# Two-layer graph network: section one-hot, ring order and two weighed groups on DVE

## The chip, the cores and the metric

The kernel runs on one core of one Trainium2 chip. The metric is the device time in microseconds (us) of one execution. Engines: PE (TensorE), DVE (VectorE), ACT (ScalarE), POOL (GpSimd) and SP (SyncE, which only issues DMAs here). Before the change three timed runs gave 5452.59, 5456.64 and 5456.85 us, median 5456.64.

## The reference

There are 12500 nodes with 64 features, and 400000 edges sorted by destination. Layer 0 gathers, weighs and sums the normalised rows of the sources and multiplies the sums by a 64x64 matrix; layer 1 adds an edge product before a ReLU and has a small two-step perceptron behind the sums. Cut to what matters:

```
def L0(h, src, dst, edge_w, weight, b):
    degs = segment_sum(ones, dst);  norm = where(degs > 0, rsqrt(degs), 0)
    msg  = (h * norm)[src] * edge_w
    return (segment_sum(msg, dst) * norm) @ weight.T + b

def L1(h, src, dst, edge_attr, We, be, W1, b1, W2, b2):
    msg  = relu(h[src] + edge_attr @ We + be)
    return relu((h + segment_sum(msg, dst)) @ W1 + b1) @ W2 + b2

x = x + L0(relu(layernorm(x)), ...)
x = x + L1(relu(layernorm(x)), ...)
```

## The kernel before

The 400000 edges are 125 rounds of 3200 (25 tiles of 128). In layer 0, 104 rounds (NB) get their source rows from a table in SBUF by one-hot matmuls. The other 21 rounds are cut into 105 sections of 5 tiles, one section per iteration, whose rows POOL gathers from DRAM with 5 indirect DMAs. POOL also scatters the attributes of 3 sections per iteration, 15 indirect DMAs, into the order in which layer 1 will want them.

One table round goes through three iterations of `first_layer`. In iteration i round i is sorted: its edges are put into 98 cells of 128 nodes with 64 places each. DVE marks cells, ranks and places; PE counts cells and sorts, five `sort_values(i, s)`; ACT scales the cell marks by key and weight, `scale_cells(i, s)`, into a ring of 4 buffers, so that s = 4 has to wait until sort 0 has read its buffer; `mark_cells` of the next round waits for all five (`b_cast`). Round i-1 is turned (`turn_sorted`, `cell_rows`), stored by SP and spread back over all partitions in 7 broadcast DMAs (`spread_rows`), each waiting for the marking that frees its slot of `lo_rows`. Round i-2 is found and summed, in 7 groups (beats 0 to 6), g being the group:

- DVE `mark_rows(r, g)` makes the one-hot `lo_oh` (L1188, 0.69 us), one group ahead of the beat; at the end of iteration i it marks group 0 of round i-1.
- PE `find_rows(r, g)`, 28 matmuls at L1520, writes the found rows to PSUM.
- ACT `weigh_rows(r, g)`, 7 multiplications at L793, copies them to `found` times the edge weight.
- DVE `mark_nodes(r, g)` makes the one-hot of the destinations, a product of 784 elements recorded at L901, the helper `mul`.
- PE `sum_rows(r, g)`, 14 matmuls at L1531, adds up the round in PSUM, one beat behind the find. DVE `add_round` (128x112 at L901) adds the round to `agg` in the next iteration.

The section goes beside it: ACT stages its indices (`stage_next`, L730, beat 5, after `scale_cells(i, 4)`), POOL gathers (L617), DVE makes the one-hot (`mark_window` behind find 4, `weigh_window` behind `mark_places`), PE sums it at beat 4 (`window_sums`, L1484), DVE adds it (`add_section`). At beat 6, behind its weighing, ACT waits for the last scatters to land, stages the next indices (`stage_scatter`, L748) and itself issues the 3 loads of attributes (L750) for which POOL's next 15 scatters (L654) wait. Behind that stand ACT's `slot_weights` (L760) and `sorted_out` (L801), which PE's `turn_sorted` (L1511) waits for.

The order on each engine is the written order; an engine stops at each wait. Buffers are rings by g modulo their length: 4 for `lo_rows`, 3 for `lo_oh`, 2 for `found`, for its PSUM bank and for the node one-hots. `done_before(b, g, ring)` is the count of groups that has to be reached before group g of round b may overwrite its buffer. With a ring of 3 and 7 groups, group 0 follows group 6 in the same `lo_oh` buffer. On PE, at beat 5, find 5 and sum 4 come before `sort_values` 0 and 1, at beat 6 find 6 and sum 5 before 2 to 4, and then sum 6.

Layer 1 finds 62 rounds in the same manner (`mark_rows1`, `find_rows1`, `sum_rows1`, with the same `lo_oh` ring), and gathers the other 63.

Of the kernel before, what the change touches and what calls it, by code (L numbers as in the profile page):

```python
# [5 lines left out]
def gnn_preln_two_layers(nc, x, src, dst, edge_attr, edge_weight, w0, b0, we, be, w1, b1, w2, b2, out):  # L6
# [14 lines left out]
    N, D = x.shape  # L21
# [40 lines left out]
    RING = 4  # L62
    BEATS = NGRP
# [18 lines left out]
    with ctx:  # L82
# [129 lines left out]
        found = eamem[:, 0:2 * GT * D].rearrange("p (u m d) -> p u m d", u=2, m=GT)  # L212
# [5 lines left out]
        spare_start, at = part(m, at, SL)  # L218
        idx_f, rel_f, wgt_f = flat(idx[:, :, :], "r k"), flat(rel, "r k"), flat(wgt, "r k")
# [54 lines left out]
        def found_p(g):  # L274
            return ps[:, 1 + g % 2, 0:GT * D].rearrange("p (m d) -> p m d", d=D)
# [45 lines left out]
        b_kv = sem("b_kv")  # L321
# [93 lines left out]
        def _(sp):  # L415
# [69 lines left out]
            def spread_rows(r, g):  # L485
                wait(sp, b_hot, done_before(r, g, SLOTS))
                sp.dma_start(lo_rows[:, g % SLOTS, :], lo_dram[one(r), g * GW:(g + 1) * GW].rearrange("o e -> (o e)")
                             .partition_broadcast(P)).then_inc(b_lo_loaded[g % SLOTS], 16)
# [38 lines left out]
            def second_layer(i):  # L527
# [6 lines left out]
                for k in range(BEATS):  # L534
                    if within(i, 0, SL - 1):
                        u = k % SLOTS
                        sp.wait_ge(b_hot, done_before(NB + i, k, SLOTS))
# [5 lines left out]
                        wait(sp, c_tr, 2 * done_before(i, k, SLOTS))  # L543
# [141 lines left out]
        def _(act):  # L685
# [71 lines left out]
            def slot_weights(r):  # L757
                act.wait_ge(b_slot, r + 1)
                wait(act, b_msg, NGRP * r)
                nc.scalar.copy(slot_w, slot_kv[:, 1, :]).then_inc(b_weight, 1)  # L760
# [42 lines left out]
            def first_layer(i, late=False):  # L803
                sorts, turns, finds = within(i, 0, NB - 1), within(i, 1, NB), within(i, 2, NB + 1)
                for beat in range(BEATS):
# [11 lines left out]
                    if finds:  # L817
                        weigh_rows(i - 2, beat)
# [37 lines left out]
            def second_layer(i):  # L856
                finds = within(i, 0, SL - 1)
                for k in range(BEATS):
                    n = NGRP * i + k
                    if finds:  # L860
                        act.wait_ge(b_found, n + NGRP * NB + 1)
                        act.wait_ge(b_agg, done_before(NB + i, k, 2))
# [34 lines left out]
        def _(dve):  # L897
# [189 lines left out]
            def layer(L):  # L1087
# [95 lines left out]
                def mark_rows(r, g):  # L1183
# [3 lines left out]
                    wait(dve, b_found, done_before(r, g, 3))  # L1187
                    nc.vector.tensor_scalar(lo_oh[:, g % 3, :, :, :].rearrange("p m h q -> p (m h q)"), lo_rows[:, u, :],  # L1188
                                            lo_col[:, 0:1], None, ALU.is_equal).then_inc(b_hot, 1)

                def mark_nodes(r, g):
                    dve.wait_ge(b_d, r + 1)
                    wait(dve, b_agg, done_before(r, g, 2))
# [13 lines left out]
                def add_section(i, rounds_added):  # L1207
                    base = dve.value_load(meta_row[0:1, one(NB * SECTIONS + i)], min_val=0, max_val=N - 1)
# [3 lines left out]
                def first_layer(i, late=False):  # L1212
# [45 lines left out]
                    if gathers:  # L1258
                        weigh_window(i)
# [25 lines left out]
                def mark_rows1(r, k):  # L1285
# [3 lines left out]
                    dve.wait_ge(b_found, done_before(NB + r, k, 3))  # L1289
                    nc.vector.tensor_scalar(lo_oh[:, k % 3, :, :, :].rearrange("p m h q -> p (m h q)"), lo_rows[:, u, :],  # L1290
                                            lo_col[:, 0:1], None, ALU.is_equal).then_inc(b_hot, 1)

                def mark_nodes1(r, k):
                    dve.wait_ge(c_in, r + 1)
                    dve.wait_ge(b_agg, done_before(NB + r, k, 2))
# [128 lines left out]
        def _(pe):  # L1424
# [82 lines left out]
            def turn_sorted(r):  # L1507
                pe.wait_ge(b_evac, r + 1)
                wait(pe, b_lo, r)
                pe.sem_inc(turn, 1)  # L1510
                nc.tensor.transpose(turned, slot_kv[:, 0, :], ident[:, :]).then_inc(b_turned, 1)  # L1511

            def find_rows(r, g):
# [3 lines left out]
                wait(pe, b_msg, done_before(r, g, 2))  # L1517
                for n in range(GT):
                    for h in range(2):
                        last = nc.tensor.matmul(found_p(g)[h * POS:(h + 1) * POS, n, :], lo_oh[:, g % 3, n, h, :],  # L1520
# [3 lines left out]
            def sum_rows(r, g):  # L1524
                pe.wait_ge(b_msg, NGRP * r + g + 1)
# [3 lines left out]
                for n in range(GT):  # L1529
                    h = n % 2  # L1530
                    last = nc.tensor.matmul(round_p[h * D:(h + 1) * D, :], found[:, g % 2, n, :], slot_oh[:, g % 2, n, :],  # L1531
# [3 lines left out]
            def first_layer(i):  # L1535
                sorts, turns, finds = within(i, 0, NB - 1), within(i, 1, NB), within(i, 2, NB + 1)
                for beat in range(BEATS):
                    if finds:
                        find_rows(i - 2, beat)
                    if beat == 0 and turns:  # L1540
# [16 lines left out]
                if finds:  # L1557
                    sum_rows(i - 2, NGRP - 1)
# [13 lines left out]
            def find_rows1(i, k):  # L1572
                pe.wait_ge(c_ev, 2 * (NGRP * i + k) + 2)
                pe.wait_ge(b_msg, done_before(NB + i, k, 2))
                w = we_s[:, :, :].rearrange("p j d -> p (j d)")
                for n in range(GT):
# [7 lines left out]
                    for h in range(2):  # L1584
                        last = nc.tensor.matmul(found1_p(k)[h * POS:(h + 1) * POS, n, :], lo_oh[:, k % 3, n, h, :],  # L1585
# [3 lines left out]
            def sum_rows1(i, k):  # L1589
                pe.wait_ge(b_msg, NGRP * (i + NB) + k + 1)  # L1590
# [41 lines left out]
            for L in range(2):  # L1632
                if L == 0:
                    first_rounds(pe, first_layer)
                    pe.wait_ge(left_ready, 1)
# [94 lines left out]
```

## Time and profile before

| | |
|---|---|
| median of three runs | 5456.64 us |
| the profiled execution: its own time, its span | 5460.2 us, 5457.9 us |
| busy share of the span: PE, DVE, ACT, POOL | 80%, 67%, 61%, 70% |
| granted TensorE clock, mean of the span | 0.904 of full |

The page shows the span in 40 slices; a digit is the busy share of a slice in tenths. Layer 0 ends in slice 23, layer 1 follows:

```profile
PE   1277777777777777777777775999999999999999
DVE  8788778887877787777777764444444444444443
ACT  5488888888888888888888853333333333333332
POOL 4277777777777777777777747777777777777774
PEclk7688888888888888888888877999999999999999
```

A time after "idle before" is how long the engine stood idle ahead of an instruction, and the name behind the arrow is what ended that idle time.

### The profile page before, as it was taken

To read this page: it belongs to the slowest core of one execution; us is meant where nothing else is said; L and a number is where in the kernel's file an instruction comes from. 1 tells how busy PE (TensorE), PEld (TensorE's weight loads), DVE (VectorE), ACT (ScalarE), POOL (GpSimd) and SP (SyncE) were. 2 spreads that over 40 slices of the span, in tenths; PEclk is the share of its full clock that TensorE was granted. 3 is DMA by queue.
4 is the path that set the end of the run, shared out by engine and by line. 5 is a ranking of instruction groups with operands and counts; after the bars stand their busy time and mean duration, and the time that the engine had idled before them with its cause. 6 is when DMAs were issued, how large, how long until landed. Compare 5 with 4: busy or idle time off the path is not lost. (4 is left out here: it accounts for less than half of the span.)

```text
span 5457.9 us, 201433 instructions
## 1 busy us (share of the span) xinstructions
PE 4366.4 (80%) x71174; PEld 3655.4 (67%) x71174; DVE 3632.4 (67%) x6083; ACT 3334.8 (61%) x13887; POOL 3834.9 (70%) x3727
## 2 busy tenths in 40 slices
PE   1277777777777777777777775999999999999999
PEld 1266766777677767667776774777777777777775
DVE  8788778887877787777777764444444444444443
ACT  5488888888888888888888853333333333333332
POOL 4277777777777777777777747777777777777774
PEclk7688888888888888888888877999999999999999
DMA  1333333433343333222322224444444444444443
GB/s 65 128 109 108 111 101 111 108 110 102 109 110 105 108 92 79 77 79 79 82 77 80 77 82 112 113 111 111 113 108 111 111 113 111 111 113 109 109 111 81
DMA packets 530594, 550.73 MB, mean 101 GB/s; under 512 B 121200, under 2 KB 492048, under 8 KB 529527
## 3 DMA queue, kind: packets, MB, share of 16 engines
q1 hardware_dynamic: 369093, 430.11, 27.3%
q0 software_dynamic: 116800, 94.44, 9.0%
q10 hardware_dynamic: 44640, 25.42, 1.9%
q8 instruction: 32, 0.52, 0.0%
q14 instruction: 29, 0.24, 0.0%
HBM read 457.36 MB, written 92.22 MB: 101 GB/s over the span
## 5 line engine op out<-in xcount | busy, mean ns | idle before, releaser
L617 POOL DMA_INDIRECT g<-table,stage x2100 | 2062.5, 982 | 873.0 <-issue 593.2
L654 POOL DMA_INDIRECT slot_attributes<-g,stage_slot x1550 | 1669.0, 1077 | 554.7 <-issue 457.1
L783 ACT ACTIVATE xres<-xres,quad 128x98 f32<-128x98 bf16 x4160 | 1176.3, 432 | 98.1 <-PE ps L1502 97.7
L793 ACT ACTIVATE ea<-ps,rows 128x64 f32<-128x64 f32 x5096 | 1145.6, 367 | 91.5 <-PE ps L1520 89.2
L1520 PE MATMUL ps<-rows 128*64 128x64 f32 x20384 | 910.4, 243 | 186.0 <-DVE rows L1188 185.9
L1520 PEld LDWEIGHTS ps<-rows 128*64 128x64 f32 x20384 | 809.8, 153 | 233.3 <-DVE rows L1188 218.5
L863 ACT ACTIVATE relw<-ps 128x448 f32<-128x448 f32 x434 | 236.7, 545 | 1191.8 <-PE ps L1585 1054.9
L1531 PE MATMUL ps<-rel_b,ea 128*64 128x112 f32 x10192 | 832.7, 287 | 139.6 <-ACT ea L793 134.3
L1531 PEld LDWEIGHTS ps<-rel_b,ea 128*64 128x64 f32 x10192 | 684.8, 154 | 176.7 <-ACT ea L793 164.8
L1188 DVE TENSOR_SCALAR rows<-rows,lo_col 128x896 f32<-128x896 bf16 x728 | 499.3, 686 | 452.6 <-PE ps L1520 450.5
L901 DVE TENSOR_TENSOR rel_b<-ps,rows 128x784 f32<-128x784 f32 x728 | 704.9, 968 | 59.5 <-PE ps L1531 59.4
L1585 PEld LDWEIGHTS ps<-rows 128*64 128x64 f32 x12152 | 426.3, 138 | 242.7 <-issue 222.2
L1585 PE MATMUL ps<-rows 128*64 128x64 f32 x12152 | 546.5, 230 | 0.0
L1502 PE MATMUL ps<-xres 128*64 128x98 f32 x8320 | 525.4, 271 | 0.0
L1502 PEld LDWEIGHTS ps<-xres 128*64 128x64 f32 x8320 | 470.9, 151 | 0.0
L901 DVE TENSOR_TENSOR rel_b<-ps,relw 128x784 f32<-128x784 f32 x434 | 417.7, 962 | 74.1 <-PE ps L1596 72.8
L901 DVE TENSOR_TENSOR agg<-agg,ps 128x32 f32 (+1 forms) x586 | 124.1, 212 | 503.1 <-PE ps L1484 298.0
L901 DVE TENSOR_TENSOR msg<-ps,g 128x320 f32<-128x320 f32 x315 | 154.0, 489 | 425.5 <-PE ps L1477 424.5
L1596 PE MATMUL ps<-rel_b,relw 128*64 128x112 f32 x6076 | 432.4, 267 | 0.0
L1290 DVE TENSOR_SCALAR rows<-rows,lo_col 128x896 f32<-128x896 bf16 x434 | 320.0, 737 | 160.5 <-issue 87.3
L1596 PEld LDWEIGHTS ps<-rel_b,relw 128*64 128x64 f32 x6076 | 339.0, 137 | 77.2 <-issue 77.2
L1578 PE MATMUL ps<-we_s,relw 128*128 128x256 f32 x868 | 305.0, 433 | 46.9 <-ACT relw L854 46.9
(193 smaller groups left out, 6061.9 us busy)
## 6 DMA issues: line engine op xcount, KB each, us to landing
rows<-cell_rows SPq DMA_DIRECT2D x1162, 224.0 KB
slot_attributes<-g SPq DMA_DIRECT2D x62, 784.0 KB
relw<-slot_attributes SPq DMA_DIRECT2D x434, 112.0 KB
g<-table,stage POOLq DMA_INDIRECT x2100
ea<-in_edge_attr_dram SPq DMA_DIRECT2D x315, 80.0 KB
g<-in_edge_attr_dram ACTq DMA_DIRECT2D x310, 80.0 KB
slot_attributes<-g,stage_slot POOLq DMA_INDIRECT x1550
table<-rows SPq DMA_DIRECT2D x20, 312.5 KB
```

The source lines that it names most:

```text
L617: nc.gpsimd.indirect_dma_start(out=g[:, s, j, :], out_offset=None, in_=table_dram[L][:, :], in_offset=bass.IndirectOffsetOnAxis(ap=stage[: ...
L654: nc.gpsimd.indirect_dma_start(out=ea_dram[:, :], out_offset=bass.IndirectOffsetOnAxis(ap=stage_slot[:, c:c + 1], axis=0), in_=ea_out[:, u ...
L783: last = nc.scalar.mul(cells_kw[s % RING][:, j, v, :], cell_oh[:, k, :], kv_row[:, v, k:k + 1])
L793: last = nc.scalar.mul(found[:, g % 2, n, :], found_p(g)[:, n, :], slot_w[:, m:m + 1])
L901: return nc.vector.tensor_tensor(o, a, b, op)
L1188: nc.vector.tensor_scalar(lo_oh[:, g % 3, :, :, :].rearrange("p m h q -> p (m h q)"), lo_rows[:, u, :], lo_col[:, 0:1], None, ALU.is_equal ...
L1290: nc.vector.tensor_scalar(lo_oh[:, k % 3, :, :, :].rearrange("p m h q -> p (m h q)"), lo_rows[:, u, :], lo_col[:, 0:1], None, ALU.is_equal ...
L1502: last = nc.tensor.matmul(slots_p[h * POS:(h + 1) * POS, :, :], pos_oh[:, s * TILES + j, :], cells_kw[s % RING][:, j, :, h * HALF:(h + 1) ...
L1520: last = nc.tensor.matmul(found_p(g)[h * POS:(h + 1) * POS, n, :], lo_oh[:, g % 3, n, h, :], tab[:, h * HALF + g * GT + n, :], start=True, ...
L1531: last = nc.tensor.matmul(round_p[h * D:(h + 1) * D, :], found[:, g % 2, n, :], slot_oh[:, g % 2, n, :], start=(g == 0 and n < 2), stop=(g ...
L1585: last = nc.tensor.matmul(found1_p(k)[h * POS:(h + 1) * POS, n, :], lo_oh[:, k % 3, n, h, :], tab[:, h * HALF + k * GT + n, :], start=Fals ...
L1596: last = nc.tensor.matmul(round1_p[h * D:(h + 1) * D, :], found1[:, k % 2, n, :], slot_oh[:, k % 2, n, :], start=(k == 0 and n < 2), stop= ...
```

## The change

Five edits, all but one in layer 0:

1. The section's `mark_window` moves on DVE from behind find 4 to behind the ranking in the partition, and `weigh_window` from behind `mark_places` to behind the folding of starts.
2. The buffer of each group is read from a tuple instead of g modulo a length. `lo_rows` and the node one-hots keep their order. `lo_oh` gets (0, 1, 2, 0, 1, 2, 1): group 6 takes buffer 1, so group 0 of the next round follows group 3, and group 1 follows group 6. Layer 1 uses this order too. `found` and its PSUM bank get a third buffer, for group 6 only; its bank is the one that `turned` lies in, so find 6 also waits for `b_lo`.
3. DVE weighs groups 4 and 5, one product of 7 x 64 elements each out of PSUM, group 4 behind `find(5, 6)`, group 5 behind `find(6, 7)`; ACT weighs 0 to 3 and 6. PE waits for the semaphore of whoever weighs a group (`wait_weighed`, `wait_found_free`).
4. On PE sum 6 of a round moves behind find 0 of the next round, and the sorts of beats 5 and 6 behind the sums.
5. DVE reads the start of the section into a register ahead of `find(6, 7)`, and the addition stays behind it.

The diff, cut to these:

```diff
+    DVE_WEIGHS, ACT_WEIGHS = (4, 5), (0, 1, 2, 3, 6)
+    ON_ACT = len(ACT_WEIGHS)
+    SLOT_AT, HOT_AT, FOUND_AT, PAIR_AT = (0, 1, 2, 3, 0, 1, 2), (0, 1, 2, 0, 1, 2, 1), (0, 1, 0, 1, 0, 1, 2), (0, 1, 0, 1, 0, 1, 0)
...
-            return ps[:, 1 + g % 2, 0:GT * D].rearrange("p (m d) -> p m d", d=D)
+            return ps[:, (1, 2, 0)[FOUND_AT[g]], 0:GT * D].rearrange("p (m d) -> p m d", d=D)
...
-        def done_before(b, g, ring):
-
-            if g >= ring:
-                return NGRP * b + g - ring + 1
-            last = max(n for n in range(NGRP) if n % ring == g)
-            return NGRP * b - NGRP + last + 1
+        def done_before(b, g, at):
+
+            sooner_here = [n for n in range(g) if at[n] == at[g]]
+            if sooner_here:
+                return NGRP * b + sooner_here[-1] + 1
+            return NGRP * b - NGRP + max(n for n in range(NGRP) if at[n] == at[g]) + 1
+
+        def wait_weighed(eng, r, g):
+
+            if g in DVE_WEIGHS:
+                wait(eng, b_msg_dve, len(DVE_WEIGHS) * r + DVE_WEIGHS.index(g) + 1)
+            else:
+                wait(eng, b_msg, ON_ACT * r + ACT_WEIGHS.index(g) + 1)
+
+        def wait_found_free(eng, r, g):
+            sooner_here = [n for n in range(g) if FOUND_AT[n] == FOUND_AT[g]]
+            if sooner_here:
+                wait_weighed(eng, r, sooner_here[-1])
+            elif not isinstance(r, int) or r > 0:
+                wait_weighed(eng, r - 1, max(n for n in range(NGRP) if FOUND_AT[n] == FOUND_AT[g]))
...
             def weigh_rows(r, g):
                 act.wait_ge(b_found, NGRP * r + g + 1)
-                wait(act, b_agg, done_before(r, g, 2))
+                wait(act, b_agg, done_before(r, g, FOUND_AT))
                 if g == 0:
                     act.wait_ge(b_weight, r + 1)
                 for n in range(GT):
                     m = g * GT + n
-                    last = nc.scalar.mul(found[:, g % 2, n, :], found_p(g)[:, n, :], slot_w[:, m:m + 1])
+                    last = nc.scalar.mul(found[FOUND_AT[g]][:, n, :], found_p(g)[:, n, :], slot_w[:, m:m + 1])
                 last.then_inc(b_msg, 1)
...
-                    if finds:
+                    if finds and beat in ACT_WEIGHS:
                         weigh_rows(i - 2, beat)
...
-                    wait(dve, b_found, done_before(r, g, 3))
-                    nc.vector.tensor_scalar(lo_oh[:, g % 3, :, :, :].rearrange("p m h q -> p (m h q)"), lo_rows[:, u, :],
...
+                def weigh_rows(r, g):
+                    dve.wait_ge(b_found, NGRP * r + g + 1)
+                    wait(dve, b_agg, done_before(r, g, FOUND_AT))
+                    dve.wait_ge(b_weight, r + 1)
+                    mul(found[FOUND_AT[g]], found_p(g), slot_w[:, g * GT:(g + 1) * GT].unsqueeze(2).to_broadcast([P, GT, D])
+                        ).then_inc(b_msg_dve, 1)
...
                         rank_in_partition(i)
+                    if gathers:
+                        mark_window(0, NB * TPR + i * TILES).then_inc(oh_made, 1)
 
                     find(2, 3)
                     if sorts:
                         choose_starts(i)
                         fold_starts(i)
+                    if gathers:
+                        weigh_window(i)
 
                     find(3, 4)
-                    if gathers:
-                        mark_window(0, NB * TPR + i * TILES).then_inc(oh_made, 1)
                     if sorts:
                         rank_in_cells(i)
 
                     find(4, 5)
                     if sorts:
                         mark_places(i)
-                    if gathers:
-                        weigh_window(i)
                     if isinstance(i, int) and i == NB:
                         any_left()
 
                     find(5, 6)
+                    if finds:
+                        weigh_rows(i - 2, 4)
                     if not late and within(i, 0, SL - 1):
                         slot_addresses(i)
                     if gathers:
-                        add_section(i, i - 2)
+                        base = start_of_section(i)
 
                     find(6, 7)
+                    if finds:
+                        weigh_rows(i - 2, 5)
+                    if gathers:
+                        add_section(i, i - 2, base)
...
-                wait(pe, b_msg, done_before(r, g, 2))
+                wait_found_free(pe, r, g)
+                if FOUND_AT[g] == 2:
+                    pe.wait_ge(b_lo, min(r + 2, NB) if isinstance(r, int) else r + 2)
+                    if isinstance(r, int) and r == NB - 2:
+                        pe.wait_ge(left_ready, 1)
+                    pe.sem_inc(turn, 1)
...
             def sum_rows(r, g):
-                pe.wait_ge(b_msg, NGRP * r + g + 1)
+                wait_weighed(pe, r, g)
...
                         find_rows(i - 2, beat)
+                    if beat == 0 and within(i, 3, NB + 2):
+                        sum_rows(i - 3, NGRP - 1)
                     if beat == 0 and turns:
                         turn_sorted(i - 1)
                     if beat == 1 and sorts:
                         count_cells(i)
                     if finds and beat >= 1:
                         sum_rows(i - 2, beat - 1)
-                    if sorts:
-                        for s in {5: (0, 1), 6: (2, 3, 4)}.get(beat, ()):
-                            sort_values(i, s)
...
-                if finds:
-                    sum_rows(i - 2, NGRP - 1)
+                    if sorts:
+                        for s in {5: (0, 1), 6: (2, 3, 4)}.get(beat, ()):
+                            sort_values(i, s)
```

## Rows read from the trace of the kernel before

**Rows 1.** Two stretches: busy us of PE, PEld, DVE, ACT, POOL; PEclk (granted), DMA share, GB/s.

```profile
250.00:3150.00 2900.00, 2150.21 (x43157) 2028.32 (x43157) 2305.63 (x3555) 2481.72 (x10754) 2144.98 (x2012) 0.87 0.35 96
3400.00:5400.00 2000.00, 1954.86 (x25248) 1420.53 (x25245) 971.55 (x1880) 634.70 (x2487) 1461.75 (x1517) 1.00 0.45 110
```

**Rows 2.** Waits from 400 to 3000 us: total us, times, longest.

```profile
DVE rows L1188 <- PE ps L1520: 394.1, 90, 6.2
...
PE ps L1484 <- DVE oh L901: 280.9, 91, 4.1
...
ACT stage_slot L748 <- DMA slot_attributes<-g,stage_slot: 83.6, 47, 3.2
```

**Rows 3.** The scatters, 400 to 3000 us: count, min/median/max ns, first and last start.

```profile
L654 POOL DMA_INDIRECT slot_attributes<-g,stage_slot x1354: 965/972/2212, 399.1 to 2998.7; - x194
```

**Rows 4.** Timeline, POOL and ACT, a slow landing: start, us, engine, line, operation.

```profile
1514.78 1.59 POOL L654 DMA_INDIRECT slot_attributes<-g,stage_slot  x1 [0.30 <-issue]
...
1534.16 1.25 POOL L654 DMA_INDIRECT slot_attributes<-g,stage_slot  x1 [0.30 <-issue]
...
1538.04 0.21 ACT L748 CAST stage_slot<-relw 128x15 int32 x1 [1.56 <-DMA slot_attributes<-g,stage_slot]
...
1541.27 0.94 POOL L617 DMA_INDIRECT g<-table,stage  x1 [0.30 <-issue]
...
1543.58 1.05 POOL L654 DMA_INDIRECT slot_attributes<-g,stage_slot  x1 [1.36 <-DMA g<-in_edge_attr_dram]
```

**Rows 5.** Timeline, POOL and ACT, the round before, a fast landing.

```profile
1504.68 0.97 POOL L654 DMA_INDIRECT slot_attributes<-g,stage_slot  x1 [0.30 <-issue]
...
1507.15 0.34 ACTq L750 DMA_DIRECT2D g<-in_edge_attr_dram  x1
```

**Rows 6.** Timeline, DVE, the same round.

```profile
1506.14 0.69 DVE L1188 TENSOR_SCALAR rows<-rows,lo_col 128x896 f32<-128x896 bf16 x1 [3.90 <-PE ps L1520]
...
1507.63 2.70 DVE L901 TENSOR_TENSOR xres<-ps,msg 128x2450 bf16<-128x2450 f32 x1
...
1511.36 0.27 DVE L901 TENSOR_TENSOR agg<-agg,ps 128x112 f32 x1
...
1523.80 0.69 DVE L1188 TENSOR_SCALAR rows<-rows,lo_col 128x896 f32<-128x896 bf16 x1
...
1527.02 0.32 DVE L901 TENSOR_TENSOR oh<-oh,relw 128x160 f32<-128x160 f32 x1
...
1533.88 0.69 DVE L1188 TENSOR_SCALAR rows<-rows,lo_col 128x896 f32<-128x896 bf16 x1 [3.41 <-PE ps L1520]
```

**Rows 7.** Timeline, PE and its weight loads (PEld), the same round.

```profile
1504.94 1.00 PEld L1520 LDWEIGHTS ps<-rows 128*64 128x64 f32 x28
...
1505.81 0.83 PEld L1531 LDWEIGHTS ps<-rel_b,ea 128*64 128x64 f32 x14
...
1506.50 1.01 PEld L1502 LDWEIGHTS ps<-xres 128*64 128x64 f32 x20
...
1509.09 0.88 PEld L1531 LDWEIGHTS ps<-rel_b,ea 128*64 128x64 f32 x14
...
1527.58 0.62 PE L1484 MATMUL ps<-oh,g 128*64 128x32 f32 x9 [3.89 <-DVE oh L901]
...
1529.43 0.18 PEld L1531 LDWEIGHTS ps<-rel_b,ea 128*64 128x64 f32 x1
```

**Rows 8.** Timeline, ACT, the scaling that waits for sort 0.

```profile
1532.20 2.78 ACT L783 ACTIVATE xres<-xres,quad 128x98 f32<-128x98 bf16 x10 [0.76 <-PE ps L1502]
```

**Rows 9.** The stretch behind that idle time: PE busy us, PEclk (granted clock), DMA share, GB/s.

```profile
1527.50:1531.00 3.50, 3.42 (x54) 0.53 0.48 114
```

**Rows 10.** Timeline, DVE, the same place one round later.

```profile
1563.71 0.78 DVE L1188 TENSOR_SCALAR rows<-rows,lo_col 128x896 f32<-128x896 bf16 x1 [4.31 <-PE ps L1520]
```

**Rows 11.** DVE products that read PSUM: busy us, mean ns of one.

```profile
L901 DVE TENSOR_TENSOR rel_b<-ps,rows 128x784 f32<-128x784 f32 x632 | 612.0, 968 | 40.8 <-PE ps L1531 40.8
...
L901 DVE TENSOR_TENSOR oh<-ps,relw 128x160 f32<-128x160 f32 x90 | 28.4, 315 | 0.0
```

More of the change, by code:

```diff
@@ L211, in gnn_preln_two_layers @@
         slot_oh = wide_b[:, 0:4 * GT * DW].bitcast(fp32).rearrange("p (u m d) -> p u m d", u=2, m=GT)
-        found = eamem[:, 0:2 * GT * D].rearrange("p (u m d) -> p u m d", u=2, m=GT)
+        found = [eamem[:, u * GT * D:(u + 1) * GT * D].rearrange("p (m d) -> p m d", d=D) for u in range(2)]
         m = flat(g[:, :, :, :], "s j d")
@@ L218, in gnn_preln_two_layers @@
         spare_start, at = part(m, at, SL)
+        m, at = part(m, at, GT * D)
+        found.append(m.rearrange("p (m d) -> p m d", d=D))
         idx_f, rel_f, wgt_f = flat(idx[:, :, :], "r k"), flat(rel, "r k"), flat(wgt, "r k")
@@ L485, in spread_rows @@
             def spread_rows(r, g):
-                wait(sp, b_hot, done_before(r, g, SLOTS))
+                wait(sp, b_hot, done_before(r, g, SLOT_AT))
                 sp.dma_start(lo_rows[:, g % SLOTS, :], lo_dram[one(r), g * GW:(g + 1) * GW].rearrange("o e -> (o e)")
@@ L542, in second_layer @@
                         rows_k = ea_dram[bass.ds(i * SLOT_ROWS + k * P * GT, P * GT), :].rearrange("(p c) d -> p (c d)", c=GT)
-                        wait(sp, c_tr, 2 * done_before(i, k, SLOTS))
+                        wait(sp, c_tr, 2 * done_before(i, k, SLOT_AT))
                         sp.dma_start(slot_ea[:, u, :], rows_k).then_inc(c_ea_loaded[u], 16)
@@ L758, in slot_weights @@
                 act.wait_ge(b_slot, r + 1)
-                wait(act, b_msg, NGRP * r)
+                wait(act, b_msg, ON_ACT * r)
+                wait(act, b_msg_dve, len(DVE_WEIGHS) * r)
                 nc.scalar.copy(slot_w, slot_kv[:, 1, :]).then_inc(b_weight, 1)
@@ L1186, in mark_rows @@
                     dve.wait_ge(b_lo_loaded[u], r * (16 * uses) + (32 if g >= SLOTS else 16))
-                    wait(dve, b_found, done_before(r, g, 3))
-                    nc.vector.tensor_scalar(lo_oh[:, g % 3, :, :, :].rearrange("p m h q -> p (m h q)"), lo_rows[:, u, :],
+                    wait(dve, b_found, done_before(r, g, HOT_AT))
+                    nc.vector.tensor_scalar(lo_oh[:, HOT_AT[g], :, :, :].rearrange("p m h q -> p (m h q)"), lo_rows[:, u, :],
                                             lo_col[:, 0:1], None, ALU.is_equal).then_inc(b_hot, 1)
@@ L1205, in add_round, with start_of_section, add_section @@
                     mul(a, a, round_p, ALU.add).then_inc(b_added, 1)
-                def add_section(i, rounds_added):
-                    base = dve.value_load(meta_row[0:1, one(NB * SECTIONS + i)], min_val=0, max_val=N - 1)
+                def start_of_section(i):
+                    return dve.value_load(meta_row[0:1, one(NB * SECTIONS + i)], min_val=0, max_val=N - 1)
+                def add_section(i, rounds_added, base):
                     wait(dve, b_added, rounds_added)
@@ L1509, in turn_sorted @@
                 wait(pe, b_lo, r)
+                wait(pe, b_msg, ON_ACT * r - ON_ACT)
                 pe.sem_inc(turn, 1)
@@ L1516, in find_rows @@
                 pe.wait_ge(b_hot, NGRP * r + g + 1)
-                wait(pe, b_msg, done_before(r, g, 2))
+                wait_found_free(pe, r, g)
[4 more added lines that the diff above has]
+                    pe.sem_inc(turn, 1)
                 for n in range(GT):
                     for h in range(2):
-                        last = nc.tensor.matmul(found_p(g)[h * POS:(h + 1) * POS, n, :], lo_oh[:, g % 3, n, h, :],
+                        last = nc.tensor.matmul(found_p(g)[h * POS:(h + 1) * POS, n, :], lo_oh[:, HOT_AT[g], n, h, :],
                                                 tab[:, h * HALF + g * GT + n, :], start=True, stop=True)
@@ L1530, in sum_rows @@
                     h = n % 2
-                    last = nc.tensor.matmul(round_p[h * D:(h + 1) * D, :], found[:, g % 2, n, :], slot_oh[:, g % 2, n, :],
+                    last = nc.tensor.matmul(round_p[h * D:(h + 1) * D, :], found[FOUND_AT[g]][:, n, :], slot_oh[:, g % 2, n, :],
                                             start=(g == 0 and n < 2), stop=(g == NGRP - 1 and n >= GT - 2))
@@ L1584, in find_rows1 @@
                     for h in range(2):
-                        last = nc.tensor.matmul(found1_p(k)[h * POS:(h + 1) * POS, n, :], lo_oh[:, k % 3, n, h, :],
+                        last = nc.tensor.matmul(found1_p(k)[h * POS:(h + 1) * POS, n, :], lo_oh[:, HOT_AT[k], n, h, :],
                                                 tab[:, h * HALF + k * GT + n, :], start=False, stop=(n in (3, GT - 1)))
@@ L1634, in _ @@
                     first_rounds(pe, first_layer)
+                    sum_rows(NB - 1, NGRP - 1)
                     pe.wait_ge(left_ready, 1)
```

18 lines of the change are left out of this document (9 added, 9 removed).

## The prediction, made before the changed kernel was run

> **What bounds the kernel now.** I first read the stretches: from 250 to 3150 us (layer 0) no engine is full, PE has 2150 of 2900 us, ACT 2482, DVE 2306, and PE was granted 0.87 of its clock; from 3400 to 5400 (layer 1) PE is busy in 1955 of 2000 us at 1.00 [rows 1]. The change touches layer 1 only in which slot of a ring a group uses, and nothing that PE waits for there hangs on it, so I leave layer 1 at its time. Layer 0 must be bound by a loop of waits, and the waits view names its links: DVE for a find by PE, 394 us in 90 rounds; PE for the section one-hot by DVE, 281 us; ACT for the landing of the scatters, 84 us in 47 [rows 2].
>
> 1354 scatters of layer 0 began between 399.1 and 2998.7; at 15 to a round that is 28.82 us for a round [rows 3]. There are two loops, and neither has slack worth the name.
>
> The first runs over POOL. Its 15 scatters begin at 1514.78, the last ends at 1534.16 + 1.25 = 1535.41 (20.63 us); ACT waits for them to land until 1538.04 (2.63) before it may load the next attributes, and these have landed when the next scatters begin, 1543.58 (5.54): 28.80 us [rows 4]. The five gathers between end at 1542.21 and alone would let the scatters begin at 1542.5, so 27.7 us is what POOL can do when nothing is late.
>
> The second runs through DVE and PE. DVE works without a gap from 1506.14 to the end of the section's weighing, PE starts its window sums at 1527.58 after 3.89 us idle, goes through find 5, sum 4, sorts 0 and 1 and find 6, and only then may DVE mark the next round's rows, because group 0 shares a buffer with group 6: 1533.88, 3.41 us idle [rows 6, 7]. That is 27.74 us. The next one is longer: 1563.71, 29.83 us, with 4.31 idle at this place [rows 10]. Their mean is 28.8, the pace of the first loop: long rounds are those in which ACT stood still for the landing.
>
> **The change part by part.** *Section one-hot sooner.* Nothing is added. Its marking and its weighing (0.32 us [rows 6]) go ahead of the places, and PE's window sums no longer wait; the 3.89 us in front of them go. What is late next is what PE has behind find 5, and that is sum 4.
>
> *Buffer order.* Marking the next round's group 0 no longer waits for find 6: the 3.41 us go too. In its place DVE meets the wait of the next round's cell marks on ACT's last scaling. In the old order that was hidden by 0.4 us: ACT's scaling begins at 1532.20 and takes 2.78 us [rows 8], until 1534.98, and the cell marks stand 1.49 us behind 1533.88, at 1535.37.
>
> *Products on DVE.* ACT loses 14 of 49 multiplications, but ACT is on no path that I find except through that last scaling, which waits for sort 0, so I cost this at nothing. DVE gets two products of 448 elements out of PSUM, which the trace doesn't show. The nearest rows are 160 elements at 0.315 and 784 at 0.968 us [rows 11]; in line between them 448 is 0.62, which I take, with 0.32 and 0.97 as ends. Only the first of the two (group 4) is on the path: PE's sum 4 waits for it, and sort 0 and sort 1 stand behind sum 4 in PE's queue. The other is done while PE sorts.
>
> *The last sum after the next find.* Sum 6 moves behind find 0 of the next round. DVE's addition of the round (1511.36) waits for it, so find 0 (0.87 us) is now on that path. *Sort after the sums* changes nothing at beat 5 but that order.
>
> The new loop, from the profile's rows. From DVE's addition of the round at 1511.36 to the end of the places at 1527.02 are 15.66 us, and the section's weighing, now inside, makes it 16.0 (its marking was there before) [rows 6]. Marks of rows 6 and nodes 5: as the pair 1506.14 to 1507.63, 1.49. Product 0.62, hand-over 0.05. Then PE: three sums, two finds, five sorts. At the full clock a find takes 0.87 (1504.94 to 1505.81), a sum 0.69 (to 1506.50), three sorts 2.59, so 0.86 each [rows 7]: 2.07 + 1.74 + 4.30 = 8.11, and 0.3 for the last matmuls to end, 8.4. Hand-over 0.05. Sum 16.0 + 1.49 + 0.62 + 0.05 + 8.4 + 0.05 = 26.6 us.
>
> That holds only at the full clock. PE still stands idle before sum 4: DVE has marked its rows at 1523.80 + 0.69, the find takes some 1.1, so it is done 1.4 us ahead of the places' end [rows 6], sum 4 starts 2.16 behind that, 3.6 us in all against the 3.89 of now. Behind that idle time the granted clock was 0.53 of full, so mostly 1.2 GHz instead of 2.4 [rows 9]. Its price: window sums to DVE's start took 1533.88 - 1527.58 = 6.30; at the full clock 0.4 + 0.87 + 0.69 + 1.72 + 1.15 = 4.83, so 1.47 us. I charge the same: 28.1. In the long round the place cost another 4.31 - 3.41 = 0.9; I charge that in a quarter of rounds, 0.2: **28.3 us**. The second loop (DVE, sum 4, sort 0, ACT's scaling, cell marks), without find 0 and sum 6, is shorter: from the cell marks 1507.63 to 1527.02 are 19.39, with the weighing 19.7, then 2.16, sum 4 to the scaling 1532.20 - 1529.43 = 2.77, scaling 2.78 and 0.1: 27.5.
>
> The Trainium skill, "TensorE: Matmul & The Clock Gate", section "HAM oscillation — how this bites in real kernels", has it that idle gaps between bursts of matmuls bring the half clock back, and that this, not the matmul count, sets such a loop. By that rule the new wait on DVE pays the price in every round; without it the loop would be at 26.6. The trace agrees for the gap of 3.89 us.
>
> POOL's loop must fit below 28.3, and here I rest on a second effect. The 2.63 us of landing are not always so: in the round before, the scatters end at 1504.68 + 0.97 = 1505.65 and ACT, behind the same wait, issues its loads at 1507.15 [rows 5], 1.5 us. The difference that I see: in the slow case DVE had marked rows (1533.88 to 1534.57) just before the scatters ended, which frees a buffer and sets SP's next broadcast going into the landing; in the fast case it marked at 1506.14 to 1506.83, after. With the change this mark comes some 5 us before the cell marks and so well ahead of the last scatter. With 1.5 us the loop is 20.63 + 1.5 + 5.54 = 27.7, the same as by the gathers.
>
> The Trainium skill, "DMA: Bandwidth & Descriptors", section "SWDGE vs HWDGE vs iDMA", says that GpSimd is kept out of its descriptor rings while DVE runs in a two-port mode. A product with a PSUM operand is none by "VectorE: DVE Perf Modes", section "Why PSUM operands drop a tier", so by that the 20.63 stay; no row shows these products.
>
> **The sum.** 28.82 - 28.3 = 0.52 us, times 101 rounds (104 less the three that fill the pipeline) = 53 us. The profiled execution took 5460.2 us (span 5457.9); it would be 5407. The median of the runs, 5456.6, is 3.6 lower, so 5404.
>
> **Rivals.** *POOL's loop holds.* Its rounds already take 28.80 whatever the others do, and if the landing stays at 2.63 nothing is gained: 5456. For it: both kinds of rounds come out at the same pace. Against: the landing of 1.5 us.
>
> *Slower: PE's queue behind DVE.* Sorts that were ready stand behind sum 4, which stands behind a DVE product, and PE starts them at the half clock. If rounds go on alternating as now, long ones 29.83 - 27.74 = 2.09 above short ones, because ACT stands still for a landing while PE cools, the mean is 28.1 + 1.05 = 29.15, 33 us more: 5490. For it: the path has 0.87 of find and 2.1 of DVE work that were not on it. It decides once clock and stalls cost over 2.2 us a round on top of 26.6. A product of 0.97 instead of 0.62 adds 35 us to any case, one of 0.32 takes 30.
>
> *The clock stays up.* If the gap no longer brings the half clock, the loop of 26.6 lies below POOL's 27.7: 1.12 x 101 = 113 us, 5344. For it: 3.6 is a little less than 3.89, and PE has the window sums and find 5 nearer to it.
>
> **How the numbers follow.** Forecast 0.42, POOL's loop 0.20, slower 0.24, clock stays up 0.14. What can be told from no change is 0.2%, 11 us. Faster 0.42 + 0.14 = 0.56; same 0.19; slower 0.24 + 0.01 of POOL's case = 0.25. The range goes from a little below the fastest case, 5335, to the slow one, 5490; the forecast's own, with the two ends of the product, is 5374 to 5439.
>
> **What would show it.** Right: in layer 0 rounds of 28.3 by the scatter starts; no wait of PE for the section one-hot and none of DVE for find 6; in their place PE before sum 4 waits for the DVE product, and DVE before the cell marks for ACT and before the round's addition for PE; landings nearer 1.5 us; granted clock still about 0.87. Wrong: scatter starts still 28.8 apart with ACT waiting for landings in most rounds; a product far from 0.62; DVE's wait at the addition over 2 us; or a layer 1 that moves by more than 5 us.

## The result

The changed kernel takes 5473.78 us (median of eight runs, 5469.60 to 5476.54) against 5458.25 for the kernel before (eight runs, 5452.59 to 5461.57): a ratio of 1.0028, interval 1.0017 to 1.0039. It is slower by 15.5 us, where 5404 and faster was forecast as likeliest. The profiled execution has a span of 5469.3 us. The time lies inside the stated range, but its direction was wrong.

Two stretches of the kernel after; the columns are those of [rows 1]: busy us of PE, PEld, DVE, ACT and POOL, granted clock, DMA share, GB/s.

```profile
250.00:3150.00 2900.00, 2163.39 (x42991) 2048.74 (x42993) 2431.34 (x3740) 2187.10 (x9298) 2090.33 (x2000) 0.87 0.35 95
3400.00:5400.00 2000.00, 1954.15 (x25267) 1420.94 (x25262) 975.67 (x1883) 630.01 (x2489) 1472.79 (x1519) 1.00 0.44 111
```

In layer 0 DVE has 126 us more and ACT 295 us less, as the diff says; layer 1 is as it was, 1954 us of PE in 2000. Between 400 and 3000 us:

```profile
L673 POOL DMA_INDIRECT slot_attributes<-g,stage_slot x1343: 965/970/1598, 400.2 to 2999.7; - x192
```

1343 scatters where there were 1354 [rows 3]. Counted from cell marks to cell marks, a round takes 29.01 us on average, 0.16 more than before (the table behind the experiments), and over some hundred rounds that is the 15 us. The waits of the kernel after in the same stretch (total us, times, longest):

```profile
ACT xres L803 <- PE ps L1537: 477.5, 90, 5.5
...
PE ps L1561 <- DVE rows L1208: 363.7, 209, 2.1
...
PE ps L1572 <- DVE ea L921: 294.2, 90, 3.6
DVE xres L921 <- ACT xres L803: 252.0, 90, 2.9
POOL g L636 <- ACT stage L749: 207.3, 90, 3.2
...
DVE agg L921 <- PE ps L1572: 50.3, 54, 1.3
```

The two waits of [rows 2] that the change was to end are gone: DVE's 394 us for find 6 and PE's 281 us for the section one-hot. In their place stands a ring of waits, once in each of the 90 rounds: PE waits for DVE's product before sum 4 (L1572), ACT waits for PE's sort 0 (L1537), DVE waits for ACT's scaling before the cell marks. PE also waits 364 us for rows that DVE has yet to mark, mostly between the cell marks and the places, where DVE works almost without a pause. POOL now waits in every round for ACT to stage its indices, 2.3 us of the round. These two waits in the kernel before:

```profile
PE ps L1520 <- DVE rows L1188: 158.6, 132, 1.8
...
POOL g L617 <- ACT stage L730: 75.0, 42, 2.7
```

One round in order of time (start, us, engine, line, operation):

```profile
1506.84 0.61 DVE L921 TENSOR_TENSOR ea<-ps,rows 128x448 f32<-128x448 f32 x1
...
1507.50 1.57 PE L1572 MATMUL ps<-rel_b,ea 128*64 128x112 f32 x13 [3.17 <-DVE ea L921]
...
1508.68 0.43 PE L1537 MATMUL ps<-xres 128*64 128x98 f32 x1
...
1510.89 2.79 ACT L803 ACTIVATE xres<-xres,quad 128x98 f32<-128x98 bf16 x10 [5.38 <-PE ps L1537]
...
1513.82 2.71 DVE L921 TENSOR_TENSOR xres<-ps,msg 128x2450 bf16<-128x2450 f32 x1 [2.73 <-ACT xres L803]
...
1532.14 1.81 DVE L921 TENSOR_TENSOR xres<-ps,rows 128x1600 f32<-128x1600 f32 x1
...
1536.01 1.57 PE L1572 MATMUL ps<-rel_b,ea 128*64 128x112 f32 x13 [3.58 <-DVE ea L921]
```

Product, sum 4, sort 0, scaling, cell marks, places, product: 1507.50 to 1536.01 is 28.5 us. The next round is longer, since DVE also waits at the addition of the round for sum 6 (around here the rounds go by turns, 28.56 us with next to no wait at the addition and about 29.5 with one of 1.0):

```profile
1542.38 2.71 DVE L921 TENSOR_TENSOR xres<-ps,msg 128x2450 bf16<-128x2450 f32 x1 [2.77 <-ACT xres L803]
...
1547.12 0.28 DVE L921 TENSOR_TENSOR agg<-agg,ps 128x112 f32 x1 [0.96 <-PE ps L1572]
```

The clock around sum 4 (PE busy us, granted clock, DMA share, GB/s), to be set beside [rows 9]:

```profile
1504.00:1507.40 3.40, 0.33 (x12) 0.98 0.41 86
1507.40:1510.90 3.50, 3.40 (x42) 0.54 0.53 144
1510.90:1514.00 3.10, 3.10 (x83) 1.00 0.28 76
```

The half clock still falls on the first work behind the idle time. Before, that was the window sums and find 5, on the way to find 6; now it is sum 4 and sort 0, on the way to the cell marks.

### The profile page after: what moved, and what is told of

Its sections match the earlier page's. It is cut to its first block, busy times and chain, and to the rows that moved or that the text cites. A ratio compares the mean times of both kernels' runs of the same rounds, so it can differ in the third digit from the quotient of the medians.

```text
span 5469.3 us, 201615 instructions
## 1 busy us (share of the span) xinstructions
PE 4386.3 (80%) x71174; PEld 3683.3 (67%) x71174; DVE 3775.9 (69%) x6291; ACT 3036.4 (56%) x12431; POOL 3802.6 (70%) x3727
## 3 DMA queue, kind: packets, MB, share of 16 engines
q1 hardware_dynamic: 369093, 430.11, 27.2%
## 4 chain that ended last, share of the span: by engine, by line
PE 56%; DVE 29%; issue 8%; ACT 2%; DVEq 2%; POOL 1%; DMA 1%; SPq 0%; ACTq 0%; POOLq 0%
PE ps L1626 9%; PE ps L1537 8%; DVE xres L921 8%; DVE rel_b L921 7%; PE ps L1637 7%; PE ps L1572 6%; DVE rows L1208 5%; PE ps L1619 5%; PE ps L1561 4%; PE ps L1623 4%; PE ps L1510 2%; PE ps L1519 2%; PE ps L1605 2%; PE ps L1512 2%; DVE quad L1164 2%
## 5 line engine op out<-in xcount | busy, mean ns | idle before, releaser
L673 POOL DMA_INDIRECT slot_attributes<-g,stage_slot x1550 | 1651.2, 1065 | 484.7 <-issue 472.1
L1561 PE MATMUL ps<-rows 128*64 128x64 f32 x20384 | 850.6, 236 | 419.3 <-DVE rows L1208 418.5
L1561 PEld LDWEIGHTS ps<-rows 128*64 128x64 f32 x20384 | 759.0, 148 | 484.3 <-DVE rows L1208 468.8
L1572 PE MATMUL ps<-rel_b,ea 128*64 128x112 f32 x8736 | 740.0, 300 | 341.4 <-DVE ea L921 336.7
L1572 PEld LDWEIGHTS ps<-rel_b,ea 128*64 128x64 f32 x8736 | 600.7, 160 | 373.3 <-DVE ea L921 351.5
L813 ACT ACTIVATE ea<-ps,rows 128x64 f32<-128x64 f32 x2912 | 649.6, 346 | 88.9 <-PE ps L1561 80.7
L1537 PE MATMUL ps<-xres 128*64 128x98 f32 x8320 | 604.9, 299 | 2.7 <-DVE xres L921 2.6
L1626 PEld LDWEIGHTS ps<-rows 128*64 128x64 f32 x12152 | 425.6, 137 | 242.7 <-issue 222.2
L1208 DVE TENSOR_SCALAR rows<-rows,lo_col 128x896 f32<-128x896 bf16 x728 | 531.9, 731 | 47.4 <-issue 45.6
L1537 PEld LDWEIGHTS ps<-xres 128*64 128x64 f32 x8320 | 545.1, 169 | 3.0 <-DVE xres L921 3.0
L1626 PE MATMUL ps<-rows 128*64 128x64 f32 x12152 | 545.7, 229 | 0.0
L921 DVE TENSOR_TENSOR xres<-ps,msg 128x2450 bf16<-128x2450 f32 x104 | 281.9, 2710 | 289.8 <-ACT xres L803 289.8
L1325 DVE TENSOR_SCALAR rows<-rows,lo_col 128x896 f32<-128x896 bf16 x434 | 305.8, 705 | 77.4 <-DMA rows<-cell_rows 36.7
```

The source lines that it names most:

```text
L673: nc.gpsimd.indirect_dma_start(out=ea_dram[:, :], out_offset=bass.IndirectOffsetOnAxis(ap=stage_slot[:, c:c + 1], axis=0), in_=ea_out[:, u ...
L813: last = nc.scalar.mul(found[FOUND_AT[g]][:, n, :], found_p(g)[:, n, :], slot_w[:, m:m + 1])
L921: return nc.vector.tensor_tensor(o, a, b, op)
L1208: nc.vector.tensor_scalar(lo_oh[:, HOT_AT[g], :, :, :].rearrange("p m h q -> p (m h q)"), lo_rows[:, u, :], lo_col[:, 0:1], None, ALU.is_e ...
L1325: nc.vector.tensor_scalar(lo_oh[:, HOT_AT[k], :, :, :].rearrange("p m h q -> p (m h q)"), lo_rows[:, u, :], lo_col[:, 0:1], None, ALU.is_e ...
L1537: last = nc.tensor.matmul(slots_p[h * POS:(h + 1) * POS, :, :], pos_oh[:, s * TILES + j, :], cells_kw[s % RING][:, j, :, h * HALF:(h + 1) ...
```

## The experiments

The theory after this reading, called Q in the expectations: the round is the ring of waits through PE's queue, in which sort 0, ready when the places are, stands behind sum 4, which waits for a DVE product. Its rivals: D, DVE's added work itself; P, POOL's loop of scatters, landing and loads.

**Sorts 0 and 1 ahead of sum 4.**

```diff
+                    if sorts and beat == 5:
+                        for s in (0, 1):
+                            sort_values(i, s)
                     if finds and beat >= 1:
                         sum_rows(i - 2, beat - 1)
...
-                        for s in {5: (0, 1), 6: (2, 3, 4)}.get(beat, ()):
+                        for s in {6: (2, 3, 4)}.get(beat, ()):
```

> The changed kernel with one edit: on PE, sorts 0 and 1 stand ahead of sum 4 at beat 5. Theory Q (PE's queue: sort 0 stands behind sum 4, sum 4 waits for DVE's product, ACT's last scaling waits for sort 0 and the next cell marks wait for that scaling): DVE's wait before the cell marks (2.8 us a round now) goes, the pace falls from 29.0 us to what POOL allows, 27.7 to 28.3, time 5335 to 5405. Theory D (DVE's 1.2 us of products set the pace): no change, 5474. Theory P (POOL's scatters, landing and loads hold 28.8 whatever else): pace 28.8, 5455.

5283.32 us, ratio to the kernel before 0.9678 (0.9662 to 0.9694). A swap in PE's queue is worth 190 us against the changed kernel, with all of DVE's products in place: D falls, P too. It is faster than Q said. What paces it now, in the waits from 400 to 2800 us:

```profile
POOL slot_attributes L673 <- issue: 403.4, 1306, 1.9
ACT stage_slot L767 <- DMA slot_attributes<-g,stage_slot: 254.9, 87, 5.6
```

and on its timeline, where scatters and gathers follow each other with 0.30 between:

```profile
1515.75 0.97 POOL L673 DMA_INDIRECT slot_attributes<-g,stage_slot  x1 [0.30 <-issue]
1517.03 0.98 POOL L636 DMA_INDIRECT g<-table,stage  x1 [0.30 <-issue]
...
1518.07 0.20 ACT L767 CAST stage_slot<-relw 128x15 int32 x1 [2.03 <-DMA slot_attributes<-g,stage_slot]
```

POOL hardly stops: 20.2 us of scatters, 6.2 of gathers, 0.7 of gaps around them, 27.1 a round on average. The last scatter ends at 1516.72 and ACT has its landing by 1518.07, 1.35 us where [rows 4] have 2.63. ACT is there early, so this is the landing itself.

**All groups weighed by ACT.** The tuples become `DVE_WEIGHS, ACT_WEIGHS = (), (0, 1, 2, 3, 4, 5, 6)` and DVE's two calls of `weigh_rows` go.

> The changed kernel with all seven groups weighed by ACT again; one-hot, rings and sum order stay. Theory Q: sum 4 finds its rows ready, sort 0 starts right behind the places, pace 27.7 to 28.3, 5335 to 5405. Theory D: the same, as DVE is relieved of 1.2 us. Theory P: 28.8, 5455. If a third thing in the change (sum 6 behind find 0) were the cost, it stays at 5474.

5302.40 us, 0.9712 (0.9696 to 0.9728). Sum 4 now starts 0.2 us behind the places and sort 0 follows it. Q and D both allowed this result, so it does not choose between them; it does show that sum 6 behind find 0 alone does not hold the kernel at 5474.

**The product for group 4 ahead of the places.**

```diff
                     find(4, 5)
+                    if finds:
+                        weigh_rows(i - 2, 4)
                     if sorts:
                         mark_places(i)
...
                     find(5, 6)
-                    if finds:
-                        weigh_rows(i - 2, 4)
```

> The changed kernel with DVE's product for group 4 ahead of the marking of places in place of behind find 5. DVE's work is the same. Theory Q: sum 4 runs while DVE marks places, sort 0 follows the places, and 0.6 us more lie ahead of the places; pace 27.7 to 28.3, 5335 to 5405. Theory D: no change, 5474. Theory P: 28.8, 5455.

5303.49 us, 0.9715 (0.9699 to 0.9731). DVE does exactly what it does in the changed kernel, in another order, and 170 us go.

**The section one-hot alone, in the kernel before** (edit 1 of the change and nothing else).

> The kernel before with the section one-hot moved as in the change and nothing else. PE's 3.9 us wait for the one-hot goes, sum 4 is done before the places are, sort 0 starts right behind them. Theory Q and D: the pace falls to POOL's floor, 27.7 to 28.3, 5335 to 5405. Theory P: no gain, 28.8, 5455 to 5460.

5307.11 us, 0.9727 (0.9711 to 0.9743). One of the five edits would have gained 151 us. The 28.8 us that POOL's loop took in the kernel before were not a floor: here rounds take 27.3.

**The buffer order alone, in the kernel before** (`lo_oh` by (0, 1, 2, 0, 1, 2, 1), nothing else).

> The kernel before with the new order of the one-hot buffers (group 6 in buffer 1) and nothing else. DVE's 3.4 us wait for find 6 goes. Theory Q: the cell marks then wait for ACT's scaling, which ended 0.4 us ahead of them, and PE still waits for the section one-hot; gain 0 to 0.4 us a round, 5415 to 5458. Theory D and P: no change, 5458. If that wait was what bound the kernel before: 5320 or less.

5326.06 us, 0.9752 (0.9735 to 0.9768), 89 us below the lowest that Q allowed, and next to the 5320 that I had given for the case that this wait bound the kernel before. The rounds now take what the short rounds of before took: 27.6 us on average, where short ones of 27.74 and long ones of 29.83 [rows 6, 10] had alternated. In all 102 rounds POOL now finds the loads landed, in 52 of 101 it had waited for them; ACT stages the scatter indices 1.5 us behind the last scatter, in those 52 it had been 2.8. So the long rounds went with the long landing, and both went when the next rows were marked earlier. That the landing made the rounds long, and that the broadcast made the landing long, is read from the order of events; no run moved the broadcast or the landing alone.

**One-hot late again in the changed kernel** (edit 1 undone).

> The changed kernel with the section one-hot back in its old places. Theory Q: window sums and find 5 then start behind the places, but they fit into the 2.1 us that PE waits for DVE's product anyway, so moving the one-hot is worth next to nothing here though it was worth 151 us alone: 5474 to 5495. If the parts simply add up: 5474 + 151 = 5625.

5322.24 us, 0.9743 (0.9727 to 0.9759). Wrong by 150 us, and the most telling run: inside the change, moving the one-hot sooner costs 152 us, though alone it gains 151. PE there, on the timeline:

```profile
1518.82 0.60 PEld L1519 LDWEIGHTS ps<-oh,g 128*64 128x64 f32 x9 [2.58 <-issue]
...
1520.80 0.18 PEld L1572 LDWEIGHTS ps<-rel_b,ea 128*64 128x64 f32 x1
...
1521.86 1.86 PEld L1537 LDWEIGHTS ps<-xres 128*64 128x64 f32 x40
...
1523.11 2.78 ACT L803 ACTIVATE xres<-xres,quad 128x98 f32<-128x98 bf16 x10 [3.03 <-PE ps L1537]
```

and its granted clock:

```profile
1518.80:1521.80 3.00, 2.95 (x50) 0.54 0.43 91
1521.80:1524.00 2.20, 2.20 (x58) 1.00 0.39 125
```

Window sums and find 5 run at the half clock while PE would have to wait for the product anyway, and the sorts behind them run at the full one: from sort 0's start to the scaling 1.25 us here, 2.21 in the changed kernel (1508.68 to 1510.89). By the table the 1.54 us a round come apart like this: 0.93 between sum 4 and the scaling (3.43 to 2.50), the rest between the cell marks and sum 4, where 0.52 is the addition, at 3.86 behind the marks in place of 4.38.

**Unused matmuls ahead of sum 4 in the changed kernel.**

```diff
+            def keep_warm(n):
+                for _ in range(n):
+                    nc.tensor.matmul(ps[0:D, 7, 2 * P:2 * P + 98], ident[:, 0:D], ident[:, 0:98], start=True, stop=True)
+
             def sum_rows(r, g):
+                if g == 4:
+                    keep_warm(30)
                 wait_weighed(pe, r, g)
```

> The changed kernel with 30 more matmuls of 98 columns on PE ahead of the wait of sum 4; their result lies in an unused part of PSUM and is read by nobody. They fill about 2.7 of the 3.6 us in which PE idles there. Theory Q with the clock: sum 4 and sort 0 then run at the full clock, from sum 4's start to ACT's last scaling 1.8 us in place of 3.4, pace 27.4 to 27.8, 5310 to 5350, granted clock above 0.91. If the half clock is no part of it: pace 29.0, 5474, or slower by what the added matmuls delay sum 4.

5422.07 us, 0.9930 (0.9913 to 0.9946). Sum 4 to the scaling fell from 3.4 to 2.0 us, but the added matmuls took 5.1 us where I had counted on 2.7:

```profile
1508.84 5.14 PE L1567 MATMUL ps<-ident 128*64 128x98 f32 x59
```

and held sum 4 up by 1.5 us. So, with 14 of them:

> The changed kernel with 14 unused matmuls of 98 columns ahead of the wait of sum 4. With 30 of them sum 4 to the last scaling took 2.0 us in place of 3.4, but they themselves ran at the half clock for 5.1 us and held sum 4 up by 1.5. 14 need 2.4 us at the half clock and are done before DVE's product. Clock theory: sum 4 starts 2.2 us behind the places again, the scaling 4.2 to 4.8 behind them (5.6 without), pace 27.3 to 27.9, 5305 to 5365. If the gain of the 30 was not the clock's: 5474.

5292.27 us, 0.9696 (0.9680 to 0.9710), 181 us faster than the changed kernel, for adding work that nobody reads:

```profile
1510.80 3.34 PE L1567 MATMUL ps<-ident 128*64 128x98 f32 x27
```

That the 30 matmuls ran at the half clock, as this expectation has it, is a misreading. The stretches of the run with 30 (PE busy us, granted clock, DMA share, GB/s) have the half clock ahead of them, on sum 3, the window sums and find 5, and the full one on them:

```profile
1505.00:1508.80 3.80, 3.80 (x62) 0.56 0.29 90
1508.80:1512.00 3.20, 3.20 (x44) 0.99 0.29 79
```

Over 98 rounds their mean granted clock was 0.997. What made them long is that each of them has two records in the trace, and the records started 0.084 us apart even at the full clock, where those of the sorts, of the same shape, start every 0.045 us (ten steps from 1514.62 to 1515.07). The sorts write to two halves of the partitions by turns and the added ones always to the same half; no run tests whether that is the reason. The 14 took 2.35 us from first start to last on average, at a clock of 0.97. The round above is one of those in which the half clock reached into them:

```profile
1507.10:1510.80 3.70, 3.68 (x52) 0.50 0.27 72
1510.80:1513.90 3.10, 3.10 (x31) 0.70 0.34 102
1513.90:1517.40 3.50, 3.50 (x89) 1.00 0.39 126
```

In both runs sum 4 started at the full clock in every round.

The pace with 14 of them, 27.2 us, is near POOL's floor, a little below what I expected, and its granted clock in layer 0 is 0.96 against 0.87. With sum 4 and sort 0 at the full clock, and PE's queue as it was, the loss is gone and more: the half clock on the path is enough to account for it. The Trainium skill, "TensorE: Matmul & The Clock Gate", section "HAM oscillation — how this bites in real kernels", has it that idle gaps between bursts of matmuls bring the half clock back. This pair of runs agrees: PE stood idle 3.3 us ahead of sum 4 in the changed kernel and its clock behind that was 0.51, and with the gap filled it was 1.00. In the page's own kernel, by its figures, the half clock costs 26.7 of 211 us and waits for DMAs 76.4. Here too it is not the clock alone that sets the loop, as the prediction had it: with sorts 0 and 1 first the kernel is 9 us faster still, at a granted clock of 0.93 in layer 0.

**Sum 6 ahead of find 0 again in the changed kernel** (edit 4 undone in part).

> The changed kernel with sum 6 ahead of find 0 again on PE. My prediction had PE's way from sum 4 to sum 6 and DVE's addition as the loop that binds, at 28.1 us; if so it gets 0.87 us a round faster, 5385. Theory Q (the loop is the one through sort 0, ACT's scaling and the cell marks, at which sum 6 has no part): 5474, within 10.

5402.94 us, 0.9896 (0.9880 to 0.9913): 71 us, between the two expectations, so both loops count. DVE's addition comes 3.93 us behind the cell marks, 4.38 in the changed kernel, and sum 4 to the scaling takes 3.16 us in place of 3.43.

**Two that look for the floor.**

> The kernel before with the section one-hot sooner and the new order of the one-hot buffers; ACT weighs all, sum 6 stays ahead of find 0. Alone these gave 151 and 135 us. If POOL's own work (15 scatters, 5 gathers, 26.4 us and 0.6 of gaps) is the floor that both reached: pace 27.1 to 27.3, 5280 to 5307, no sum of the two gains. If the gains add: 5172.

5294.07 us, 0.9693 (0.9677 to 0.9710). The two single edits don't add; 27.2 us a round.

> The changed kernel with sorts 0 and 1 ahead of sum 4 and also sum 6 ahead of find 0. In the changed kernel the latter alone was worth 71 us, as the wait of DVE's addition lies in the loop. Here, if POOL sets the pace, it is worth nothing: 5275 to 5290. If the loop through sum 6 still binds: 5200 to 5230.

5285.34 us, 0.9681 (0.9665 to 0.9698), the same as without sum 6 moved. Of the eleven kernels the seven that free the ring of waits end between 5283 and 5307. At least two parts of the change were not undone by themselves in any run: the third `found` buffer, with find 6's wait for `b_lo`, and the new order of the one-hot buffers inside the changed kernel. The fastest of all is the changed kernel with sorts 0 and 1 ahead of sum 4, at 5283.32.

Where the round goes, means over 97 rounds of layer 0 in each trace, us. "Places" is the moment at which DVE goes on behind them; all columns from "places to sum 4" to "to next marks" count from it:

| kernel | marks to places | places to sum 4 | to sort 0 | to scaling | to next marks | round |
|---|---|---|---|---|---|---|
| before | 20.13 | 2.33 | 3.65 | 5.52 | 8.72 | 28.85 |
| changed | 20.51 | 2.15 | 3.32 | 5.58 | 8.50 | 29.01 |
| one-hot late | 19.54 | 2.51 | 3.66 | 5.01 | 7.94 | 27.47 |
| 14 unused matmuls | 20.15 | 2.24 | 2.89 | 4.15 | 7.08 | 27.24 |
| sum 6 back | 20.08 | 2.15 | 3.11 | 5.31 | 8.24 | 28.32 |
| ACT weighs | 20.36 | 0.20 | 0.98 | 3.96 | 7.00 | 27.36 |

## Why the prediction was wrong

**Right.** That both long waits would go, and which would take their place: PE for the product, DVE for the scaling and for sum 6. The product, taken as 0.62 us, measured 0.61:

```profile
L921 DVE TENSOR_TENSOR ea<-ps,rows 128x448 f32<-128x448 f32 x180 | 110.2, 612 | 0.0
```

Sum 4 starts 2.15 us behind the places, forecast 2.16. Layer 1 didn't move. POOL's loop did come loose; its floor was put at 27.7 us and was 27.1 where a run reached it. The landing was forecast at 1.5; in the changed kernel ACT comes too late to see it, and in the runs in which ACT waits for it, it took 1.35.

**The step that failed** is the sum "the new loop" with its clock term. I had 27.5 us for the loop through the scaling and 28.1, then 28.3, for the one through sum 6; the round is 29.0.

*The price of the half clock was taken from the wrong work, and from one round.* From sum 4 to the scaling I wrote 2.77 us, from [rows 7, 8]. In that round PE had already spent 1.85 us on window sums and find 5 at the half clock, so that sort 0 ran mostly at the full one. But it was a short round. In the long one behind it the same stretch took 3.57 us (PEld is the weight load at sum 4's start):

```profile
1558.47 0.18 PEld L1531 LDWEIGHTS ps<-rel_b,ea 128*64 128x64 f32 x1
...
1562.04 2.78 ACT L783 ACTIVATE xres<-xres,quad 128x98 f32<-128x98 bf16 x10 [1.13 <-PE ps L1502]
```

and there the half clock lasted longer, as the stretches show (PE busy us, granted clock, DMA share, GB/s):

```profile
1556.40:1560.00 3.60, 3.49 (x53) 0.50 0.41 131
1560.00:1563.40 3.40, 3.40 (x70) 0.73 0.09 25
```

The mean of the kernel before was already 3.19 (5.52 - 2.33 in the table). In the changed kernel nothing stands between the product and sum 4, and it is 3.43 (5.58 - 2.15). So the term was 0.66 too small, 0.42 of it because I read a single round, and 0.24 is what the changed kernel added. With the one-hot late it is 2.50, with the 14 unused matmuls 1.91.

In the other loop, 10.73 us pass from sum 4 to DVE's addition (8.50 + 4.38 - 2.15), where I had 10.12: 8.45 at the full clock and 1.67 for the clock. With the 14 unused matmuls, at the full clock throughout, it is 8.79 (7.08 + 3.95 - 2.24, where 3.95 is the addition behind the marks there). So the half clock costs 1.9 us a round there, 1.47 and 0.2 were charged, and the work itself was 0.34 too short. The rest of the 0.7 us by which this loop was too short, 0.1, lies on DVE. The round that I showed as long has PE at half speed until past 1540.

*Two loops through one engine are not the longer of the two.* DVE waits at the cell marks for the one and 4 us on at the addition for the other; the round at 1542 pays both, 2.77 and 0.96. The places come 20.51 us behind the marks, forecast 19.7; of the 0.8 more, 0.65 is that second wait (the addition at 4.38 behind the marks, 3.73 before).

*"What is late next" was asked of waits and not of the clock.* I took away PE's 3.89 us of waiting and asked what stood behind it, but left the 3.6 us in front of sum 4 at the price of before. Behind the idle time, while DVE makes the product, the window sums and find 5 are cheap work to spend the half clock on. Moved ahead of it they left it to sum 4 and sort 0. One-hot late and the 14 matmuls show it from both sides.

**What was weighed wrongly.** The slower rival, PE's queue behind DVE, was nearly this, at 29.15 us and 5490, and got 0.24. Its threshold, 2.2 us a round of clock and stalls on top of 26.6, was passed: 2.4. But I thought of the old alternation going on, with ACT standing still for a landing. ACT waits for no landing here, and what makes every second round or so longer is the wait at the addition; the half clock on sum 4 is in all of them. The two loops that I had read in the kernel before as equally strong were not independent: marking the next rows earlier ended the long rounds and the long landings together, and the one-hot alone all but ended them, with POOL waiting for the loads in 13 rounds of 100. And I took 28.8 us to be close to what the kernel could do, with 27.7 as POOL's best; it was 1.7 above the 27.1 that runs reached, and single edits got most of the way.

## What to carry to other kernels

When an engine's queue is about to wait for a new producer, list what is ready behind it: putting two ready sorts first was worth 190 us, all other edits untouched. Where TensorE idles in each round, see which work comes first behind the gap, since that is what paid the half clock in the changed kernel and with the one-hot late; an edit that only removes a wait can hand that bill to the critical path. Test the parts of a bundled edit one by one: here the same part was worth 151 us gained alone and 152 us lost in company.

## What the runs showed of the hardware

Matmuls that nobody reads can pay for themselves: 14 of 98 columns a round brought the granted clock of layer 0 from 0.87 to 0.96 and gained 181 us. With 30 of them sum 4 ran at the full clock too, but they took 5.1 us at a granted clock of 0.99 or more, held up the queue by 1.5 us and gained only 52. What such work costs has to be measured: theirs was nearly twice that of sorts of the same shape, 0.084 us for a record against 0.045. The landing of a scatter of 128 rows took 1.35 us in nearly all rounds of the run with sorts 0 and 1 first, where ACT was waiting for it early. In the kernel before it took 2.6 to 3.0 in most of the rounds in which ACT waited for it; in the one of [rows 4, 6] DVE had just freed a buffer for a broadcast, but that this is the cause is not shown.
